# A decoder block on one core: H in five early chunks, tile 0's softmax by halves, and unread products around the expert selection

### What is the reference?

```python
# T=512, N=2, D=256; x has 1024 rows of 256
x = x + attn(layernorm(x))                # L2-distance self-attention, 16 heads
x = x + xattn(layernorm(x), ctx, ctx)     # 16 heads of 64, context of 64 rows
x = x + ffn(layernorm(x))                 # 8 experts

def xattn(queries, keys, values):
    q, k, v = (queries @ Wq + bq), (keys @ Wk + bk), (values @ Wv + bv)   # split in heads
    att = softmax(q @ k.T / sqrt(64), axis=-1)
    return (att @ v) @ Wo + bo

def ffn(x):    # B=2, S=512: N=1024 rows, E=8, F=1024
    route_prob = softmax(xf @ Ws + bs).T
    route_vals, routes = top_k(route_prob, k)      # k = int(N / E) rows of each expert
    h = gelu(xf[routes] @ W1 + b1)
    out = (h @ W2 + b2) * route_vals[..., None]
    return zeros.at[routes].add(out)
```

### What was edited?

Five chunks of H come in part 1 instead of four, and chunks 5 and 6 stand before the first step of part 2, chunk 7 before the fourth. Of chunks 6 and 7 ScalarE writes the high part and, by a second copy, the raw products to SBUF; GpSimd subtracts, in place of VectorE. The waits for banks in the first steps are set per bank. Tile 0's scores signal by half, its maxima and shift go in halves of eight heads, and GpSimd scales its probabilities in two halves. In part 3 the two ranks are added on VectorE and transposed once, instead of four products (two accumulated pairs of instructions). Products of the identity with itself into a bank that nobody reads stand at four more places of TensorE's stream, and at the old place there are 14 instead of 9.

The diff, cut to its core:

```diff
-        (WqT, mixT, _, ctxT, Wv, Wo), late, ffn = overlay(
+        (WqT, mixT, _, ctxT, Wv, Wo), (_, H_raw), late, ffn = overlay(
             [("WqT", [P, NC, D], F32), ("mixT", [P, MC, T, P], F32), ("room", [P, 2 * D], F32),
...
              ("Wo", [P, NC, D], F32)],
+            [("beside3", [P, 20 * D], F32), ("H_raw", [P, CB, D], F32)],
             [("prob", [P, 2, HX, CK], F32), ("xn2", [P, 2, D], F32), ("xT_hi", [P, 2, MC, P], F32R),
...
         V_ready = sem("V_ready")
-        H_hi_ready, H_ready = sem("H_hi_ready"), sem("H_ready")
+        H_hi_ready, H_ready, H_raw_ready, H_late_ready = (
+            sem(n) for n in ("H_hi_ready", "H_ready", "H_raw_ready", "H_late_ready"))
         var1_ready, rstd1_ready, xn1_ready, xnT_ready, q_ready = (
...
         G_BANKS = (5, 5, 5, 5, 5, 5, 5, 2)
-        H_BANKS = ((2, 3), (2, 3), (2, 3), (2, 3), (4, 7), (5, 2), (4, 7), (5, 4))
+        H_BANKS = ((2, 3), (2, 3), (2, 3), (2, 3), (2, 3), (4, 7), (2, 5), (5, 7))
...
-        EARLY_H = 4
+        EARLY_H, BY_POOL = 5, 6
...
         def H_turns(c):
-            return [(f"H{c}{m}", H_BANKS[c][m], H_ready, 2 * c + m + 1) for m in range(2)]
+            by, n = (H_ready, c) if c < BY_POOL else (H_raw_ready, c - BY_POOL)
+            return [(f"H{c}{m}", H_BANKS[c][m], by, 2 * n + m + 1) for m in range(2)]
...
         turns += H_turns(1) + KV_turns(5) + G_turns(4) + block_turns("M", 3) + H_turns(2) + KV_turns(6)
-        turns += block_turns("y", 3) + G_turns(5) + H_turns(3) + KV_turns(7) + G_turns(6) + G_turns(7)
+        turns += H_turns(3) + block_turns("y", 3) + G_turns(5) + H_turns(4) + KV_turns(7) + G_turns(6) + G_turns(7)
         part1 = len(turns)
...
         last_of_part1 = [in_part1[b] for b in range(8)]
-        H_last = [max((2 * c + m + 1 for c in range(NC) for m in range(2) if H_BANKS[c][m] == b), default=0) for b in range(8)]
...
             KV_evac(6)
+            H_high(3)
             G_evac(5)
-            H_high(3)
+            H_high(4)
             rows2(act, 0)
...
             statistics2(2)
+            H_low(3)
             add_residual(3)
             low_parts(5)
-            H_low(3)
+            H_low(4)
             statistics2(3)
...
             KV_product(6)
+            H_product(3)
             y_product(3)
             G_product(5)
-            H_product(3)
+            H_product(4)
             KV_product(7)
...
-        H_BEFORE = ((4,), (5,), (6,), (7,))
-        H_BEFORE_ACT, H_BEFORE_EXP = ((4,), (5,), (), ()), {-2: 6, -1: 7}
-        H_BEFORE_LOW, H_AFTER_MAX = ((4,), (5,), (6,), ()), {-1: 7}
+        H_BEFORE = ((5, 6), (), (), (7,))
+        H_BEFORE_ACT, H_BEFORE_EXP = ((5,), (), (), ()), {-2: 6, -1: 7}
+        H_BEFORE_LOW = ((5,), (), (), ())
...
                     a.activation(H_hi[:, m::2, c], v3(ps[:], 2), ACT.Copy).then_inc(H_hi_ready, 1)
+                    if c >= BY_POOL:
+                        wait(act, H_late_ready, c - BY_POOL)
+                        a.activation(H_raw[:, m::2], v3(ps[:], 2), ACT.Copy).then_inc(H_raw_ready, 1)
             return H_chunk
...
+        def pool_H(pool, c, batches):
...
+            pool.wait_ge(H_hi_ready, 2 * c + 2)
+            pool.wait_ge(H_raw_ready, 2 * (c - BY_POOL) + 2)
+            nc.gpsimd.tensor_tensor(H_lo[:, batches, c], H_raw[:, batches], raw(H_hi[:, batches, c]),
+                                    ALU.subtract).then_inc(H_late_ready, 1)
...
         x2T_ready, logits_full = sem("x2T_ready"), sem("logits_full")
+        first_scores_full, first_prob_ready = sem("first_scores_full"), sem("first_prob_ready")
         last_xn3_ready, last_prob_ready = sem("last_xn3_ready"), sem("last_prob_ready")
...
                 n = cur.n
-                pe.wait_ge(prob_ready, n + 1)
                 wait(pe, PT_ready, 2 * n)
                 for g in range(2):
-                    if k is H_STEPS[-1]:
-                        pe.wait_ge(H_ready, H_last[4 + g])
+                    if n == 0:
+                        pe.wait_ge(*last[4 + g])
+                        if g == 0:
+                            pe.wait_ge(first_prob_ready, 1)
+                    if n > 0 or g == 1:
+                        pe.wait_ge(prob_ready, n + 1)
                     prob_transposes(n, g)
...
                 wait(pe, shifted, n - 1)
-                if n < 2:
-                    pe.wait_ge(H_ready, max(H_last[2 * s:2 * s + 2]))
                 for g in range(2):
+                    if n < 2:
+                        pe.wait_ge(*last[2 * s + g])
                     cols = slice(g * 512, (g + 1) * 512)
...
                                       G_lo[:, m, b, cols], m == 0, m == MC - 1)
+                    if n == 0 and g == 0:
+                        mm.then_inc(first_scores_full, 1)
                 mm.then_inc(scores_full, 1)
...
                 wait(pe, x2_ready, n)
-                if k is H_STEPS[-1]:
-                    pe.wait_ge(H_ready, 2 * NC)
+                if n == 0:
+                    pe.wait_ge(*last[7])
+                    pe.wait_ge(H_ready, 2 * BY_POOL)
+                if n in (0, NJ):
+                    pe.wait_ge(H_late_ready, NC - BY_POOL + n // NJ)
                 for g in range(2):
...
         def PT_high(act, n):
...
+            if n == 1:
+                act.wait_ge(H_late_ready, NC - BY_POOL + 1)
...
                 pool.wait_ge(rsum_ready, n + 1)
-                g.tensor_tensor(prob[:, s], prob[:, s], rsum[:, s].unsqueeze(2).to_broadcast([P, HX, CK]),
-                                ALU.mult).then_inc(prob_ready, 1)
+                for hs in (slice(0, HALF), slice(HALF, HX)) if n == 0 else (slice(0, HX),):
+                    heads = hs.stop - hs.start
+                    ins = g.tensor_tensor(prob[:, s, hs], prob[:, s, hs],
+                                          rsum[:, s, hs].unsqueeze(2).to_broadcast([P, heads, CK]), ALU.mult)
+                    ins.then_inc(prob_ready if hs.stop == HX else first_prob_ready, 1)
             if nxt.within(NT):
...
                 g.tensor_tensor(X[:, n, :], X[:, n, :], bo_bc[:], ALU.add).then_inc(x1b_ready, 1)
+            if k is STEPS[1]:
+                pool_H(pool, NC - 2, slice(0, CB))
+            if k is STEPS[2]:
+                pool_H(pool, NC - 1, slice(0, 1))
+                pool_H(pool, NC - 1, slice(1, CB))
             for nth in halves_at(k):
...
                 s, n = new.slot, new.n
-                dve.wait_ge(scores_full, n + 1)
                 wait(dve, PT_full, 2 * (n - 1))
-                for g in range(2):
-                    hs = slice(8 * g, 8 * g + 8)
-                    ps = v3(sc(s)[g][:], 8)
+                head_banks = lambda g: (slice(8 * g, 8 * g + 8), v3(sc(s)[g][:], 8))
...
+                def maxima(g):
+                    hs, ps = head_banks(g)
                     v.tensor_reduce(mx[:, s, hs], ps, AX.X, ALU.max).then_inc(max_ready, 1)
-                if k in H_STEPS and k.n in H_AFTER_MAX:
-                    H_chunk(H_AFTER_MAX[k.n])
-                for g in range(2):
-                    hs = slice(8 * g, 8 * g + 8)
-                    ps = v3(sc(s)[g][:], 8)
...
+                def shift(g):
+                    hs, ps = head_banks(g)
                     dve.wait_ge(max_ready, 2 * n + g + 1)
...
                         shifted_to = shifted_to[:, :, ::-1]
-                    ins = v.tensor_tensor(shifted_to, pairs(ps),
-                                          pairs(mx[:, s, hs].unsqueeze(2).to_broadcast([P, 8, CK])), ALU.subtract)
+                    return v.tensor_tensor(shifted_to, pairs(ps),
+                                           pairs(mx[:, s, hs].unsqueeze(2).to_broadcast([P, 8, CK])), ALU.subtract)
...
+                if n == 0:
+                    dve.wait_ge(first_scores_full, 1)
+                    maxima(0)
+                    shift(0)
+                    dve.wait_ge(scores_full, 1)
+                    maxima(1)
+                else:
+                    dve.wait_ge(scores_full, n + 1)
+                    maxima(0)
+                    maxima(1)
+                    shift(0)
+                ins = shift(1)
                 ins.then_inc(shifted, 1)
...
             for k in range(2):
-                v.scalar_tensor_tensor(out=ranks[:, k], in0=ranks[:, k], scalar=banks[1][:, 8 + k:9 + k],
-                                       in1=taken[:, k], op0=ALU.add, op1=ALU.mult).then_inc(pos_ready, 1)
+                ins = v.scalar_tensor_tensor(out=ranks[:, k], in0=ranks[:, k], scalar=banks[1][:, 8 + k:9 + k],
+                                             in1=taken[:, k], op0=ALU.add, op1=ALU.mult)
+            order(ins)
+            v.tensor_tensor(keys[:], ranks[:, 0], ranks[:, 1], ALU.add).then_inc(pos_ready, 1)
...
+        def unread(products):
...
+            for _ in range(products):
+                nc.tensor.matmul(banks[2][:, 0:P], ident[:], ident[:], start=True, stop=True)
...
         def pe_part3(pe):
...
```

(16 more changed lines are left out.)

### Where does the old version spend its time?

How to read it: one execution, slowest core, us unless ns; L and a number is a source line. 1 busy time by engine, 2 the same in 40 slices (tenths; PEclk the granted TensorE clock), 3 DMA queues, 4 the chain that set the end, 5 groups by cost and what they waited for, 6 DMA issues and landing times.

```text
span 351.9 us, 6208 instructions
## 1 busy us (share of the span) xinstructions
PE 312.6 (89%) x2200; PEld 277.3 (79%) x2200; DVE 289.1 (82%) x664; ACT 188.6 (54%) x374; POOL 198.7 (56%) x256
## 2 busy tenths in 40 slices
PE   7988999998789999999999992129999999999991
PEld 7877787776579999999999891128999998899990
DVE  2789899979988988788887877778798997999960
ACT  1576765448536565667655645790426736742230
POOL 3768898853234458877888765703264623643232
PEclk9999999999999999999999995556999999999998
DMA  8970000000000406225042437301367957621222
GB/s 244 378 251 1 3 0 2 0 2 1 0 2 15 136 16 210 71 81 182 30 149 77 134 106 241 119 1 32 95 200 191 262 154 207 151 28 32 32 30 30
DMA packets 24045, 34.26 MB, mean 97 GB/s; under 512 B 1784, under 2 KB 20560, under 8 KB 23888
## 3 DMA queue, kind: packets, MB, share of 16 engines
q1 hardware_dynamic: 20112, 29.36, 25.6%
q0 software_dynamic: 3072, 4.20, 7.0%
q10 hardware_dynamic: 832, 0.32, 0.4%
HBM read 27.58 MB, written 6.29 MB: 96 GB/s over the span
## 4 chain that ended last, share of the span: by engine, by line
PE 65%; DVE 19%; POOL 6%; issue 3%; DMA 3%; ACT 2%; POOLq 0%; DVEq 0%; ACTq 0%
PE bank L970 9%; PE bank L972 8%; PE bank L971 8%; PE bank L1742 5%; PE bank L1010 4%; PE q_banks L970 4%; PE q_banks L972 3%; PE q_banks L971 3%; PE bank L802 3%; PE bank L1743 2%; DVE flags_all L1485 2%; DMA out_x<-ybuf,idx 2%; PE q_banks L747 2%; PE bank L765 2%; PE bank L781 2%
## 5 line engine op out<-in xcount | busy, mean ns | idle before, releaser
L1816 POOL DMA_INDIRECT out_x<-ybuf,idx x16 | 26.2, 1637 | 46.9 <-DVE ybuf L1840 44.7
L1742 PE MATMUL bank<-W,h_hi 128*128 128x512 f32 x112 | 41.0, 407 | 0.2
L970 PE MATMUL bank<-H,PT_hi 128*128 128x256 f32 x128 | 36.5, 285 | 0.4 <-DVE PT_lo L1293 0.3
L1161 ACT ACTIVATE prob<-prob 128x1024 f32<-128x1024 f32 x16 | 17.0, 1060 | 36.2 <-DVE prob L1335 36.2
L972 PE MATMUL bank<-H,PT_lo 128*128 128x256 f32 x128 | 36.2, 283 | 0.0
L971 PE MATMUL bank<-H,PT_hi 128*128 128x256 f32 x128 | 36.2, 283 | 0.0
L1201 POOL TENSOR_TENSOR prob<-prob,rsum 128x1024 f32<-128x1024 f32 x15 | 28.6, 1906 | 12.1 <-DVE rsum L1310 12.1
L1795 POOL DMA_INDIRECT xg<-xn_rows,idx x16 | 20.6, 1285 | 26.0 <-DVE idx L1873 22.0
L1772 ACT ACTIVATE hbuf<-bank,b_cols 128x256 f32<-128x256 f32 x32 | 13.5, 472 | 37.1 <-PE bank L972 37.1
L1743 PE MATMUL bank<-W,h_lo 128*128 128x256 f32 x112 | 31.4, 280 | 0.0
L970 PEld LDWEIGHTS bank<-H,PT_hi 128*128 128x128 f32 x128 | 24.5, 191 | 1.5 <-issue 0.9
(11 more groups left out here) (298 smaller groups left out, 1088.6 us busy)
## 6 DMA issues: line engine op xcount, KB each, us to landing
W_raw<-in_L_ffn_W SPq DMA_DIRECT2D x8, 1024.0 KB, 5.6
W_in<-in_L_ffn_W SPq DMA_DIRECT2D x8, 1024.0 KB, 6.5
X<-in_x SPq DMA_DIRECT2D x4, 512.0 KB, 6.4
xn_rows<-xn SPq DMA_DIRECT2D x16, 128.0 KB, 1.7
out_x<-X SPq DMA_DIRECT2D x4, 512.0 KB, 3.6
Wq<-in_L_xattn_Wq SPq DMA_DIRECT2D x1, 1024.0 KB, 11.0
Wk<-in_L_xattn_Wk SPq DMA_DIRECT2D x1, 1024.0 KB, 12.3
Wv<-in_L_xattn_Wv SPq DMA_DIRECT2D x1, 1024.0 KB, 15.1
```

The source lines that it names most:

```text
L970: t.matmul(out_ps, hi, rhs_hi, start=first, stop=False)
L1742: t.matmul(v3(banks[6 + h][:], 2), h_hi[:, f, hs], W2[:, f, :, p], start=f == 0, stop=False)
L1816: g.indirect_dma_start(out_flat, bass.IndirectOffsetOnAxis(ap=idx[:, e, h:h + 1], axis=0), ybuf[:, h], None, bounds_check=last_row, oob_is ...
```

### How fast was the old version?

| | |
|---|---|
| time, median of 3 runs | 354.67 us (352.87 to 354.94) |
| profiled execution | 353.8 us, span 351.9 us |
| PE busy | 312.6 us (89%) |
| DVE busy | 289.1 us (82%) |
| ACT busy | 188.6 us (54%) |
| POOL busy | 198.7 us (56%) |
| chain that ended last | PE 65%, DVE 19%, POOL 6%, issue 3%, DMA 3%, ACT 2% |

### Faster or slower?

Change in run time: -0.39%.

The changed kernel takes 352.30 us (median of 21 runs, 351.93 to 353.35), the kernel before 353.82 us (median of 21, 352.53 to 358.30). The ratio is 0.9961, with a 95% interval of 0.9947 to 0.9975: 1.4 us less, within 1%, as forecast. The ratio leaves out one run of the kernel before, 358.30 us, which lies over 1.5% above its fastest. The profiled execution took 352.03 us, with a span of 349.9 us.

The account below looks back on a forecast made before the run. The prediction took VectorE to pace the start of cross-attention and a DMA to set the end of the selection stretch; 354.67 - 0.9 - 0.5 - 0.1 gave about 353.2 us, range 351.3 to 354.9.

Parts of the forecast that it names:

- The start of the cross-attention: Ahead of tile 0's transposes: hole of 2.80 us shrinks by 1.9 us, early chunk of H costs 1.0 us; net 0.9 us less.
- The selection: In the selection, four rank products of 1.23 us become one transpose against one small VectorE addition more: 0.5 us less.
- The clock: Unread products before the first expert raise the granted clock earlier; worth little, 0.1 us less.
- The way to the other side: Clock not earlier: fourteen unread products take 6.5 us, delaying gathered rows' transposes 1.4 us; early chunk paid in full: about 355.6 us.

Follow-up runs that it names:

- the H and softmax part alone: The change's H and softmax parts put into the kernel before, with selection and unread products as before; 352.99 us, ratio 0.9986 (0.9959 to 1.0013).

### Why was the prediction right in its total and wrong in its parts?

The forecast was 353.2 us, 1.5 us under the 354.67 us from which it started; the measured ratio of 0.9961 is 1.4 us. The main cause of the gain is the start of the cross-attention, whose path became 0.8 us shorter (45.31 us to 44.50 us, from the first product of H to tile 0's first product with H). The rest of some 0.6 us isn't on that path, nor in the selection's, where I had put it. That the total came out is luck: a term of 0.5 us was wrong, and a gain of about that size came from something I hadn't forecast. The likeliest source is the TensorE clock falling less often. The share of the new unread products in it is some 0.6 us in the medians of 24 runs without and 30 with them (352.99 and 352.35 us). The sum has one more term that I lacked: the time outside the profiled span grew by 0.3 us, from about 1.8 to 2.1 us, for a reason that wasn't tried.

**The start of the cross-attention: right, by two errors that cancel.** I said that the hole of 2.80 us shrinks by 1.9 us and that the early chunk of H costs 1.0 us before the first scores, net 0.9 us. Measured, the stretch behind the first score product shortened by 2.26 us and the one ahead of it grew by 1.45 us, net 0.8 us. The hole itself shrank by 1.1 us, to 1.34 us and 0.37 us; the other 1.1 us is the product group of one chunk of H (1.09 us), which had moved ahead of the scores. I had counted that group's cost and not its return. The cost was more than the full chunk that I had named (1.28 us), since TensorE's wait ahead of the last early products stayed at 0.81 us and absorbed none of it.

**What in it earns the time.** Tile 0's softmax by halves alone took the kernel to 352.70 us (ratio 0.9958, 0.9931 to 0.9985), as good as the whole change, though it shortened the path by 0.54 us only. Moving the chunks of H alone made it slower, 355.06 us (ratio 1.0037). The hole has two releasers: with the halves alone TensorE waits 2.18 us for VectorE's part of H, with H moved alone 3.27 us for GpSimd's scaling (1.09 us of it because a group of products had moved out of it), with both 1.71 us. Beside the halves, moving H is worth 0.26 us on the path, less than the 0.3 us that came outside the span: with the halves and the selection part but H as before the kernel took 352.43 us (ratio 0.9967), and its fastest run, 351.43 us, is under the changed kernel's 351.93 us. No run shows that moving H earned anything.

**The selection: the wrong term.** I took 0.5 us for one transpose in place of four products of 1.23 us. The four products were not all on the path: the first pair ran while VectorE still made the second rank, and VectorE had waited 1.05 us for them. With the transpose it waits 0.57 us, and the new addition takes 0.33 us with its gap, so 0.16 us were won (3.06 us to 2.90 us). Then the changed kernel loses 0.25 us before the one-hot, 0.16 us of it idle time that the profile puts down to nothing. With the four products put back, behind unread ones that delay them, the positions took 3.28 us and the gap was gone: the same time (352.53 us, ratio 0.9958). The whole stretch from the taken rows to the first expert is 12.36 us and was 12.26 us.

**The clock: right for the path, wrong for the time.** I gave 0.1 us for the earlier rise, since a DMA sets the first expert's start and the clock was up by then. In the profiled executions that holds: with the new unread products taken out the clock rose at 242.3 us instead of 234.8 us, and none of the stretches from the first product of H to the first scores, on to the first product with H, from the taken rows to the first expert and through its first layer changed by more than 0.01 us. What I left out is that a clock that is up can fall again. The granted clock fell to 0.5 for 3.4 us behind TensorE's hole ahead of tile 0's transposes in three of the six profiled executions with that hole at 2.2 us or more, and cost 1.0 and 1.1 us in the two of them whose code there also ran with the clock up. It fell there in none of the seven with 1.7 us or less of that hole, or with it filled by unread products. With the old unread products it fell once in the first expert, in five profiled executions, and cost 1.4 us. The same code met a fall or didn't, so it shows in the spread and the median. The timed runs bear this out: in the 94 runs of the kernel before that stand beside the experiments, the 14 with a mean granted clock of 0.957 have a median of 352.8 us, and the 55 with 0.950 or less (the eight above 358 us left out) one of 354.4 us. Of the changed kernel's 21 runs 18 have 0.955 or more, but its clock also rises 8 us earlier, so the two means can't be set side by side. As to the times, the fastest runs of the two kernels differ by 0.6 us (352.53 us and 351.93 us), the medians by 1.5 us. Without the new unread products the changed kernel took 353.02 us (ratio 0.9975, 0.9952 to 0.9998), and with the H and softmax part alone 352.99 us. Taken together these two exceeded 353.4 us in 9 of 24 runs, the changed kernel and the one with four rank products in none of 30. So the products' effect is there; that it works through falls of the clock is argued, from one fall seen in a profiled execution and from the lowest mean clocks (0.939 to 0.944) in the three slowest of the 24 runs. What the shorter hole ahead of tile 0's transposes adds by its fewer falls is likely and not shown.

The Trainium skill, in "TensorE: Matmul & The Clock Gate", section "Part 1: The HAM clock gate", says that the throttled clock is the default, that activity releases it, and that the number of slow products varies from run to run. It says the last of a kernel's start; the runs show the same in the midst of the work, where the same instructions took 16.45 us in one execution and 15.36 us in another. The same page of the Trainium skill also puts the ramp's penalty under 1% of a typical kernel; without any unread product the kernel took 2.3 us more than the changed one by the ratios, 0.65%, which agrees. It is still more than the whole gain of this change.

**The way to the other side: wrong in size.** I named fourteen unread products delaying the gathered rows by 1.4 us, for a total of 355.6 us; by my own terms (354.67 us, 1.4 us more, 0.6 us less at the hole with the chunk paid in full, 0.5 us less in the selection) it would have been 355.0 us. In the kernel before, alone, they took 5.45 us and delayed the first expert by 0.2 us (ratio 0.9993). In the changed kernel the products ahead of them had raised the clock, and they took 3.37 us.

### What carries over to other kernels?

Before you move work off the engine that ends a wait, look at who would end it next: here either half of the change alone left a hole of 2.2 to 3.3 us, both left 1.7 us, and the halving of the exponential and sums too left 0.6 us (351.64 us). Price a group of products that moves at both ends: here it cost 1.45 us at its new place and gave 1.09 us back at its old one. A hole of two or three microseconds in front of dense TensorE work cost, in some executions, another 1.0 or 1.1 us of half clock behind it, so a difference of medians below 0.5% has to be read with several executions and with the granted clock by windows.

### What did the runs show of the hardware?

The clock's fall was the unexpected part: stretches of 3.4 us at a granted clock of 0.5 (1.2 GHz) in the midst of work at 1.00 (2.4 GHz), behind a hole of 2.2 to 3.3 us, and once in the first expert behind a stretch in which TensorE was busy 2.80 us of 3.40 us. In them a 128x512 product took 0.63 us instead of 0.39 us.

Products that nobody reads raised the clock as real ones do (234.8 us in the changed kernel, 247.1 us without them). With eleven of them in the hole of 2.8 us (2.72 us) it stayed at 1.00 in the one profiled execution, as it did in three of the six with the hole unfilled. All the unread products of the changed kernel together are worth 2.3 us.

One VectorE instruction started 0.25 us later (0.16 us of it listed as idle) in the three kernels with the same stream on that engine, and in none of the ten others. That the instruction's place in the stream decides it is a guess; what makes the gap was not tried.

The time outside the profiled span isn't the same for all kernels: about 1.8 us in the kernel before (the median), and never under 2.03 us in the six kernels that have both the moved H and the halves.
